# Setup of a graph network kernel: the keys' fields are made at an earlier pair of blocks, turned a turn sooner and copied a turn behind TensorE; the cell table is made a pair sooner

## What was changed

Five numbers and one condition change. VectorE's check of the flag moves from behind pair 28 to behind pair 24, the making of `field` from behind pair 34 to behind pair 26, and the cell table from behind pair 44 to behind pair 42. TensorE transposes `field` in turns 9 and 10 in place of 10 and 11. ScalarE copies the transposed fields at the end of its turns 10 and 11, as before, which is now one turn behind TensorE's. No instruction is added or removed.

```diff
-        LIST_UP_AT, CHECKS_AT, FLAG_AT, FIELD_AT, CELL_AT = 12, 16, 28, 34, 44
-        LISTS_TURN, VIOL_TURN, FIELD_TURNS = 4, 6, (10, 11)
+        LIST_UP_AT, CHECKS_AT, FLAG_AT, FIELD_AT, CELL_AT = 12, 16, 24, 26, 42
+        LISTS_TURN, VIOL_TURN, FIELD_TURNS = 4, 6, (9, 10)
...
-                if t in FIELD_TURNS:
-                    for k in (2 * FIELD_TURNS.index(t), 2 * FIELD_TURNS.index(t) + 1):
+                if t - 1 in FIELD_TURNS:
+                    for k in (2 * FIELD_TURNS.index(t - 1), 2 * FIELD_TURNS.index(t - 1) + 1):
                         act.wait_ge(S["field_up"], k + 1)
                         n = min(512, SPAD - k * 512)
                         act.activation(packed[:, k * 512:k * 512 + n], flat[k % 2][:, 0:n], ACT.Copy).then_inc(S["field_taken"], 1)
```

## What the kernel has to compute

```python
h = relu(layernorm(x))
agg_src  = segment_sum(h[src], dst)              # sum of sources' rows
agg_edge = segment_sum(edge_attr_128, dst)
x = x + relu(concat([h, agg_src, agg_edge]) @ L0_W.T + L0_b)

h = relu(layernorm(x))
def sage(h, W_l, b_l, W_r):                      # mean of sources' rows
    return (segment_sum(h[src], dst) / max(deg, 1)) @ W_l + b_l + h @ W_r
h = relu(sage(h, W1_l, b1, W1_r))
x = x + relu(sage(h, W2_l, b2, W2_r))
```

## The kernel as it stood

| What | Value |
|---|---|
| Median of three runs | 1414.84 us (1412.63 to 1415.11) |
| Profiled execution, its own time | 1413.41 us |
| Profiled execution, span of the trace | 1411.7 us |
| TensorE matmul busy | 1343.0 us, 95% of the span |
| Mean granted TensorE clock | 0.982 |
| VectorE busy | 807.3 us, 57% |
| ScalarE busy | 490.9 us, 35% |
| GpSimd busy | 645.9 us, 46% |
| Chain that ended last, share of TensorE | 88% |
| Last of the 14 gathers of keys (L843): start, duration on GpSimd | 68.64 us, 0.94 us |
| Gathers of the keys' table, median time from issue to landing | 2.5 us |
| VectorE's take-out of pair 26 (L1587 to L1589) starts, last instruction starts | 79.06 us, 79.97 us |
| VectorE's take-out of pair 28 starts | 80.57 us |
| First matmul of the build (L1064) starts | 112.84 us |

### Profiler output for the unedited kernel

How to read it: one execution, slowest core, us unless ns; L and a number is a source line. 1 busy time by engine, 2 the same in 40 slices (tenths; PEclk the granted TensorE clock), 3 DMA queues, 4 the chain that set the end, 5 groups by cost and what they waited for, 6 DMA issues and landing times.

```text
span 1411.7 us, 34368 instructions
## 1 busy us (share of the span) xinstructions
PE 1343.0 (95%) x12145; PEld 1224.0 (87%) x12146; DVE 807.3 (57%) x1830; ACT 490.9 (35%) x1398; POOL 645.9 (46%) x762
## 2 busy tenths in 40 slices
PE   3769999999999999999999999999999999999996
PEld 3648999999999999998888888888888888888885
DVE  8679999999988898873455445522222222212222
ACT  2742134466788888872323323211111110000000
POOL 5400000111121221227777776277777545777775
PEclk9688999999999999999999999999999999999998
DMA  6127778888998999986545654556655555666663
GB/s 185 49 59 197 205 224 249 247 252 267 269 270 270 279 275 275 264 259 233 197 163 176 227 174 145 195 197 202 200 197 198 179 201 191 205 222 206 223 213 89
DMA packets 284485, 293.91 MB, mean 208 GB/s; under 512 B 19365, under 2 KB 249968, under 8 KB 284432
## 3 DMA queue, kind: packets, MB, share of 16 engines
q1 hardware_dynamic: 233909, 212.90, 47.6%
q0 software_dynamic: 25728, 68.65, 16.3%
q10 hardware_dynamic: 24795, 11.74, 2.9%
HBM read 245.11 MB, written 48.11 MB: 208 GB/s over the span
## 4 chain that ended last, share of the span: by engine, by line
PE 88%; ACT 3%; DMA 2%; DVE 2%; issue 2%; POOL 2%; SPq 0%; POOLq 0%; ACTq 0%; DVEq 0%
PE edge_bank L1156 43%; PE edge_bank L1090 21%; PE banks L1064 10%; PE edge_bank L1133 4%; PE edge_bank L1086 3%; PE banks L1174 3%; POOL shared L884 2%; DMA x_sb<-in_x 1%; PE banks L948 1%; ACT own L1304 1%; PE edge_bank L1163 1%; PE banks L1168 1%; DVE edge_t L1516 1%; ACT shared L1361 1%; DMA counts<-shared 0%
## 5 line engine op out<-in xcount | busy, mean ns | idle before, releaser
L884 POOL DMA_INDIRECT shared<-g_rows,list_src x546 | 532.9, 976 | 232.1 <-issue 167.1
L1156 PE MATMUL edge_bank<-g_even,shared 128*128 128x257 f16 (+1 forms) x3822 | 443.4, 272 | 1.2 <-DVE shared L1784 1.2
L1156 PEld LDWEIGHTS edge_bank<-g_even,shared 128*128 128x128 fp8e3 x3822 | 371.6, 97 | 58.8 <-DVEq L1694 1.4
L1090 PE MATMUL edge_bank<-shared 128*128 128x128 f32 x2744 | 342.9, 276 | 2.8 <-issue 2.7
L1090 PEld LDWEIGHTS edge_bank<-shared 128*128 128x128 f32 x2744 | 324.8, 193 | 4.6 <-issue 4.4
L862 POOL DMA_DIRECT2D counts<-shared x156 | 76.5, 490 | 467.3 <-ACT shared L1361 452.9
L1745 DVE SCALAR_TENSOR_TENSOR shared<-edge_bank,shared,own 128x128 f32<-128x128 f32 x98 | 34.3, 350 | 361.3 <-PE edge_bank L1156 339.5
L1156 PE MATMUL edge_bank<-shared 128*128 128x256 f16 x1911 | 225.8, 272 | 0.2 <-DVE own L1727 0.2
L1156 PEld LDWEIGHTS edge_bank<-shared 128*128 128x128 fp8e3 x1911 | 185.3, 97 | 30.7 <-DVE own L1727 0.5
L1661 DVE TENSOR_TENSOR shared<-iota,shared 128x3528 f16<-128x3528 f16 x98 | 195.3, 1993 | 27.6 <-PE banks L1064 27.5
L1361 ACT ACTIVATE shared<-banks 128x392 uint16<-128x392 f32 x312 | 151.9, 487 | 164.6 <-PE banks L1064 153.9
(11 more groups left out here) (282 smaller groups left out, 975.8 us busy)
## 6 DMA issues: line engine op xcount, KB each, us to landing
shared<-in_edge_attr SPq DMA_DIRECT2D x195, 512.0 KB, 4.6
shared<-counts SPq DMA_DIRECT2D x117, 784.0 KB
counts<-shared POOLq DMA_DIRECT2D x156, 196.0 KB, 4.0
shared<-g_rows,list_src POOLq DMA_INDIRECT x546, 2.6
shared<-hot_rows SPq DMA_DIRECT2D x20, 304.0 KB
g_rows<-shared ACTq DMA_DIRECT2D x49, 64.0 KB
g_rows<-g_even ACTq DMA_DIRECT2D x49, 64.0 KB
hot_rows<-shared SPq DMA_DIRECT2D x10, 304.0 KB, 2.2
```

What stands on the lines that cost most here:

```text
L884: pool.indirect_dma_start(ring_g[use % RING][:, t, 0:2 * D], None, g_rows[r], bass.IndirectOffsetOnAxis(ap=list_src[:, at:at + 1], axis=0) ...
L1090: mm = pe.matmul(edge_wide[bank][:, :, at], ring[:, bank * GROUP_TILES + j, :], hot_dst[u][:, k, (j - 1) * SPREAD:j * SPREAD].unsqueeze(1) ...
L1156: mm = pe.matmul(acc[s][:, 0:wide], stream8[slot][:, order[h], :], G[r % 2][:, order[h], 0:wide], start=h == 0, stop=h == BLOCKS - 1, skip ...
```

## Measured

About level: a run takes 0.48% less time than it did.

| | Before | After |
|---|---|---|
| Median | 1412.59 us (6 runs, 1411.73 to 1415.11) | 1406.60 us (6 runs, 1404.81 to 1408.64) |
| Ratio, 95% interval | | 0.9952 (0.9940 to 0.9963) |
| Profiled execution, its own time | 1413.41 us | 1408.42 us |
| Profiled execution, span of the trace | 1411.7 us | 1406.7 us |
| VectorE's list conversion (L1620) starts | 103.93 us | 98.07 us |

The change makes the kernel faster by 0.48%, with the interval 0.37% to 0.60%. The medians differ by 5.99 us. Three more runs of the kernel before lowered its median from 1414.84 to 1412.59 us, so the gain is counted from the second number. In the traces the build starts 112.84 - 106.99 = 5.85 us sooner.

What follows compares the result with a forecast made beforehand. The prediction took TensorE as busy almost without a gap from 113 us, so setup changes shift the end one for one. It summed 1414.84 - 5.7 + 0.5 to about 1409.6 us, range 1406.8 to 1412.8 us.

Steps and rivals of the forecast that it cites:

- the setup's gain comes out at the end one for one: From 113 us on TensorE is busy almost without a gap, so what the setup gains moves the end equally.
- ScalarE's copies, once they stand behind its turned rows, cost the turns nothing: In the setup, ScalarE's copies of the transposed fields, behind its turned rows, were to delay no turn.
- the cells made behind pair 42 leave the last pairs to run back to back: VectorE takes pair 42 until about 92.9 us, makes cells in 3.2 us, then takes the last three pairs until about 98.2.
- dense turns 9, 10 and 11 start at about 86.3, 89.5 and 92.5 us: TensorE's dense matmuls in the setup after the change; turn 11 at 92.5 us against 97.05 before.
- the list conversion starts at about 98.2 us: VectorE finishes the last pairs of the setup at about 98.2 us against 103.9, 5.7 us less.
- TensorE would wait only about 1 us for the fields: Fields start at about 80.7 us, ready at about 84.8; TensorE does dense turn 8 until about 83.9, then waits.
- the sum: Whole kernel: 1414.84 less 5.7 plus 0.5, about 1409.6 us.
- The first term: The whole kernel's time before the change, taken as 1414.84 us.
- The last term: Later take-out of pairs 28 and 30 frees their banks barely in time for dense turn 9; could cost 0.5 us.
- The middle term: VectorE ends the last pairs of the setup at about 98.2 us against 103.9, a gain of 5.7 us.
- The forecast's way to a slower time: Field work delays pairs 28, 30 and later dense turns beyond estimate, build starts at lower clock: near 1418 us.

## Looking back

### Why the prediction was right in its mechanism and low in its gain

The forecast was 1409.6 us, with a range of 1406.8 to 1412.8 us, and faster with a chance of 0.77. Measured were 1406.60 us and a ratio of 0.9952, so the direction held and the time lies 0.2 us below the range.

The main cause of the 0.48%: in the setup, ScalarE stood before its copies of the transposed key fields while the turned rows that TensorE needed next and the halves that VectorE needed next lay behind them in its program. In the kernel before, ScalarE waited there 5.10 us, TensorE's dense matmuls of turns 9 and 10 started 7.4 us apart where 3.1 us are usual, and VectorE waited 2.23, 3.07 and 1.07 us for ScalarE. After the change the step that holds the first field transposes took 5.0 us in place of 7.4, the one that holds the second took 3.0 in place of 4.6, VectorE's waits behind the fields came to 1.6 us in place of 6.4, and the build's first matmul started at 106.99 us in place of 112.84, 5.85 us sooner. With the copies put back ahead of those turned rows, and all else of the change kept, 3.2 us of the gain were lost.

Point by point:

- That the setup's gain comes out at the end one for one: borne out within what the runs can tell. The build starts 5.85 us sooner and the ratio stands for 6.8 us (5.2 to 8.5). With the copies put back into TensorE's own turns the setup, counted from the dense matmuls of turn 8, grew by 3.29 us and the time by 3.2 us. A single pair of executions tells less: the spans of the two profiled ones differ by 5.0 us, and what follows the setup (from VectorE's first instruction behind ScalarE's 5.43 us clearing on) took between 1298.6 and 1302.8 us in the eight profiles, with no change to its code but the added register operations.
- That ScalarE's copies, once they stand behind its turned rows, cost the turns nothing, and that the cells made behind pair 42 leave the last pairs to run back to back: held. Counted on the stretch from the dense matmuls of turn 8 to the end of the setup, the whole change is worth 31.21 - 25.74 = 5.47 us. Taking away the copies' place a turn behind costs 3.29 us of it, taking away the cell table's earlier place costs 1.49 us, and 0.69 us are left, by subtraction, for making the fields earlier. These shares hold for that order of taking away. With the copies put back, the earlier fields and cells together gave 31.21 - 29.03 = 2.18 us, and the earlier cells alone 0.94 us, in an execution whose clock fell from 98 us on. The earlier fields alone were not run, so their share, about 0.7 to 1.2 us, is argued and not measured.
- That dense turns 9, 10 and 11 start at about 86.3, 89.5 and 92.5 us: they started at 86.59, 89.59 and 92.70 us. That the list conversion starts at about 98.2 us: 98.07 us.
- That TensorE would wait only about 1 us for the fields: it waited 1.67 us, as VectorE began the fields at 81.09 us in place of the 80.7 foretold. The turned rows lay ready, so it was this wait, and nothing of ScalarE's, that set the start of dense turn 9. What it still costs was not measured.

The step that failed is the sum, "1414.84 - 5.7 + 0.5, about 1409.6 us", in two of its terms. The first term, the time of the kernel before, was a median of three runs; over six runs the kernel before has 1412.59 us, and in the later series it had 1412.51 and 1412.63 us. That is 2.25 us. The last term, 0.5 us for banks of pairs 28 and 30 that come free late, was not there: VectorE went on to the pair behind each of them at 85.81 and 86.53 us, and TensorE began dense turn 9 at 86.59 us straight behind its transposes, with no idle time. The middle term, 5.7 us for the setup up to VectorE's list conversion, measured 103.93 - 98.07 = 5.86 us, of which 0.38 us were there at turn 8 already, ahead of anything that the change touches on TensorE. With the better median, 1412.59 - 5.86 gives 1406.7 us, and 1406.60 were measured; that they agree this closely is in part chance, as the rest of the kernel scatters by more.

The forecast's way to a slower time, in which the build meets a lower granted clock at its start, made no difference: the build began at the lower level in both profiles and was back at 1.00 about 6 us after its start in both, at 119 us before and at 113 us after.

One thing was left out of the forecast. In the kernel before TensorE waits 2.36 us for the fields, and in some executions the granted clock falls behind that wait. The same setup code with the same 2.36 us wait ran at a clock of 1.00 from 88 to 96 us in one profile and at 0.57 in another, where the setup from dense turn 8 on took 34.03 us in place of 31.21. Of the four profiles with the fields at the old place the clock fell in three between 88 and 100 us. In the four with the fields at the earlier place it was 1.00 from 84 to 96 us each time. So in executions where the clock falls before, the change may gain some 2.8 us more (34.03 - 31.21). How often they occur, and so how much of the measured time this is, was not settled: a profile shows one execution of each kernel. The mean clock of a whole execution does not tell it either. It was 0.982 in the profile before and 0.993 in the one after, but most of that lies between 20 and 60 us, where the two kernels have the same instructions (0.84 and 0.56 in the two halves before, 1.00 after). The profiled execution after took 1408.42 us; the other five had a mean clock of 0.983 or 0.984 and took 1404.81 to 1408.64 us.

### What to carry to other kernels

When an engine that runs in program order copies something for later, put the copy behind what the other engines need now, even if that engine is mostly idle (ScalarE was busy 35% of the span). Its busy share does not show the cost; the work of others that stands behind its wait does. Here one condition in a loop was worth 3.3 of 5.5 us. Work that an engine on the path must do at some point is placed best where it would wait anyway; a trace shows such places as the idle time ahead of an instruction. When a change moves work to another turn, compare the steps that hold the same work, not the steps of the same number. When a forecast is a small difference from a measured time, the spread of that time counts as much as the mechanism: the median of three runs lay 2.3 us above that of six here, two fifths of the gain.

### What the runs showed of the hardware

Behind a wait of 2.36 us on TensorE the granted clock was 1.00 in one execution and 0.57 on average from 88 to 96 us in another with the same setup code (its levels are 1.2 and 2.4 GHz); the dense matmuls of one turn then took 3.60 us in place of 1.99. With one register operation added in the build ahead of each of ScalarE's waits for finished steps and of TensorE's waits for cleared banks, the kernel before was 0.19% (0.07% to 0.30%) slower, and the kernel after went from a ratio of 0.9952 to 0.9975, although ScalarE is idle for two thirds of the span. What part of that the clock has was not separated.
